# Product keys' layer in another order: similarities and outputs inside the dense part, weights spread two steps ahead, selection begun between the steps

### Which function is being tuned?

```python
inv = rsqrt(mean(x * x, axis=-1, keepdims=True) + EPS)
x_norm = x * inv * norm_w
q = (x_norm @ wq).reshape(B, T, HEADS, 2, DIM_KEY)           # 8 heads, two halves of 128
sim = einsum('bthpd,hkpd->pbthk', q, keys)                   # 64 keys for each half
s1, i1 = top_k(sim[0], 16)
s2, i2 = top_k(sim[1], 16)
all_idx = (i1[..., :, None] * 64 + i2[..., None, :])         # 256 pairs for each head
all_scores = (s1[..., :, None] + s2[..., None, :])
final_scores, pk = top_k(all_scores, 16)
final_idx = take_along_axis(all_idx, pk, axis=-1)
wd, wu = expert_down[final_idx], expert_up[final_idx]        # of 4096 rows, 256 wide
hidden = gelu(einsum('btd,bthkd->bthk', x_norm, wd)) * relu(final_scores)
out = einsum('bthk,bthkd->btd', hidden, wu)
x = x + out
```

### What was edited?

In a group's dense part, each round now holds both tiles' outputs of the group before, the hidden chunks run one round ahead of them, and the next group's four similarities follow rounds 12 to 15. The first tile's turn-over stands after round 11 (round 4 in the first group), the second's after step 2 of the spreading. VectorE makes the one-hot operands of two steps before the first is weighed and stays two ahead, and from step 5 on puts two pieces of the next selection behind each step. Selection is cut into smaller pieces, and one buffer (`wres`) moves.

```diff
-    m.wres = m.rest[:, 512:768].rearrange("p (a n) -> p a n", a=2)
+    m.wres = s0[:, 768:1024].rearrange("p (a n) -> p a n", a=2)
...
-EARLY = [6] * (GROUPS - 1) + [NQ]
-TURN_AFTER = [3] + [12] * (GROUPS - 1)
-AHEAD = (3, 5, 7, 9)
+TURN_FIRST = [4] + [11] * (GROUPS - 1)
+SIMILAR_AT = (12, 13, 14, 15)
+TURN_SECOND = 2
...
 def norms_dve(e, m, s, own, selection):
...
-            next(selection, None)
-            next(selection, None)
+            advance(selection, 32)
...
 def select_dve(e, m, s, own, i):
     def top16(vals, idxs, src, spare):
...
         for g in range(n):
             e.max(vals(g)[:, 0:8], src[:, g, :]).then_inc(*own.up())
             first.append(own.n)
-        yield
+            yield
...
+def advance(work, n):
+    for _ in range(n):
+        next(work, None)
...
 def keyed_pe(e, m, s):
...
-    def burst(g, qs):
-        for q in qs:
-            if g > 0:
-                for n in range(2):
-                    if n or q >= EARLY[g - 1]:
-                        outputs(g - 1, n, q)
-            if g < GROUPS:
-                k, b = NQ * g + q, B_HID + q % 2
...
+    def hidden(g, q):
+        k, b = NQ * g + q, B_HID + q % 2
...
     for g in range(GROUPS):
         i0, i1 = 2 * g, 2 * g + 1
-        burst(g, range(TURN_AFTER[g]))
-        turn_over(i0)
-        burst(g, range(TURN_AFTER[g], NQ))
-        turn_over(i1)
-        out_q = 0
+        hidden(g, 0)
+        hidden(g, 1)
+        for q in range(NQ):
+            if g > 0:
+                for n in range(2):
+                    outputs(g - 1, n, q)
+            if 0 < q < NQ - 1:
+                hidden(g, q + 1)
+            if q == TURN_FIRST[g]:
+                turn_over(i0)
+            if q in SIMILAR_AT and g + 1 < GROUPS:
+                half = SIMILAR_AT.index(q)
+                similar_pe(e, m, s, i0 + 2 + half // 2, half % 2)
         for step in range(2 * NS):
             spread(i0 + step // NS, step % NS)
-            if step in AHEAD and g + 1 < GROUPS:
-                similar_pe(e, m, s, i0 + 2 + AHEAD.index(step) // 2, AHEAD.index(step) % 2)
-            if step > NS:
-                upto_q = EARLY[g] * (step - NS) // (NS - 1)
-                for q in range(out_q, upto_q):
-                    outputs(g, 0, q)
-                out_q = upto_q
-    burst(GROUPS, range(NQ))
+            if step == TURN_SECOND:
+                turn_over(i1)
+    for n in range(2):
+        for q in range(NQ):
+            outputs(GROUPS - 1, n, q)
...
 def keyed_act(e, m, s):
...
-        gelus(g, range(TURN_AFTER[g]))
-        turn_over(i0)
-        gelus(g, range(TURN_AFTER[g], NQ))
+        for q in range(NQ):
+            gelu(g, q)
+            if q == TURN_FIRST[g]:
+                turn_over(i0)
+            if q in SIMILAR_AT and g + 1 < GROUPS:
+                half = SIMILAR_AT.index(q)
+                similar_act(e, m, s, i0 + 2 + half // 2, half % 2)
         turn_over(i0 + 1)
-        if g + 1 < GROUPS:
-            for half in range(4):
-                similar_act(e, m, s, i0 + 2 + half // 2, half % 2)
...
 def keyed_dve(e, m, s, own, selection):
...
+    def beginning(i):
+        yield from rest_parts_dve(e, m, s, own, i)
+        yield
+        spread(i, 0)
+        yield
+        spread(i, 1)
+
     for g in range(GROUPS):
         i0, i1 = 2 * g, 2 * g + 1
-        selection1 = select_dve(e, m, s, own, i1)
-        alternate(selection if g == 0 else select_dve(e, m, s, own, i0), selection1)
-        rest0 = rest_parts_dve(e, m, s, own, i0)
-        alternate(selection1, rest0)
-        alternate(rest0, iter(()))
-        before = None
+        second, begun = select_dve(e, m, s, own, i1), beginning(i0)
+        for kind in selection:
+            if kind == "chain":
+                advance(second, 16)
+        for kind in second:
+            if kind == "chain":
+                next(begun, None)
+        advance(begun, 6)
+        rest = rest_parts_dve(e, m, s, own, i1)
+        if g + 1 < GROUPS:
+            selection = select_dve(e, m, s, own, i0 + 2)
         for step in range(2 * NS):
-            i, k = (i0, i1)[step // NS], step % NS
-            spread(i, k)
-            if step == 2:
-                rest1 = rest_parts_dve(e, m, s, own, i1)
-                if g > 0:
-                    for n in range(2):
-                        next(rest1)
-                        add_out(i0 - 2 + n)
-                alternate(rest1, iter(()))
-            if before:
-                weigh(*before)
-            before = (i, k)
-        weigh(*before)
+            weigh(i0 + step // NS, step % NS)
+            if step + 2 < 2 * NS:
+                spread(i0 + (step + 2) // NS, (step + 2) % NS)
+            if step < 2 and g > 0:
+                add_out(i0 - 2 + step)
+            if TURN_SECOND < step < TURN_SECOND + 3:
+                advance(rest, 2)
+            if step > TURN_SECOND + 2 and g + 1 < GROUPS:
+                advance(selection, 2)
```

More of the change, by code:

```diff
@@ L1437, in top16 @@
             q = e.max_index(idxs(g)[:, 8:16], vals(g)[:, 8:16], spare[:, g, :])
+            if g < n - 1:
+                yield
         q.then_inc(*own.up())
@@ L1562, in outputs @@
         x.then_inc(s[f"out{n}_done"], 1)
-    def burst(g, qs):
-        for q in qs:
-            if g > 0:
-                for n in range(2):
-                    if n or q >= EARLY[g - 1]:
-                        outputs(g - 1, n, q)
-            if g < GROUPS:
-                k, b = NQ * g + q, B_HID + q % 2
[L1572 to L1582, removed]
+    def hidden(g, q):
+        k, b = NQ * g + q, B_HID + q % 2
+        if k == 0:
+            e.wait_ge(s["ld_down"], 16 * SPLIT)
+            e.wait_ge(s["wkey_copied"], 4)
+            e.wait_ge(s["xn_ready"], NT)
+        if k > 1:
+            e.wait_ge(s["gelu_done"], k - 1)
+        for h in range(2):
+            for c in range(KD):
+                x = e.matmul(banks[:, b, h * G2:(h + 1) * G2], m.downT[:, c, (2 * q + h) * P:(2 * q + h + 1) * P],
+                             m.xnT[:, c, g * G2:(g + 1) * G2], start=(c == 0), stop=(c == KD - 1))
+        x.then_inc(s["hid_done"], 1)
     def turn_over(i):
@@ L1604, in keyed_pe, with gelu @@
         i0, i1 = 2 * g, 2 * g + 1
-        burst(g, range(TURN_AFTER[g]))
-        turn_over(i0)
-        burst(g, range(TURN_AFTER[g], NQ))
-        turn_over(i1)
-        out_q = 0
+        hidden(g, 0)
[11 more added lines that the diff above has]
+                similar_pe(e, m, s, i0 + 2 + half // 2, half % 2)
         for step in range(2 * NS):
             spread(i0 + step // NS, step % NS)
-            if step in AHEAD and g + 1 < GROUPS:
-                similar_pe(e, m, s, i0 + 2 + AHEAD.index(step) // 2, AHEAD.index(step) % 2)
-            if step > NS:
-                upto_q = EARLY[g] * (step - NS) // (NS - 1)
-                for q in range(out_q, upto_q):
-                    outputs(g, 0, q)
-                out_q = upto_q
-    burst(GROUPS, range(NQ))
+            if step == TURN_SECOND:
[3 more added lines that the diff above has]
+            outputs(GROUPS - 1, n, q)
 def keyed_act(e, m, s):
     banks = m.banks
[L1625 to L1628, removed]
-            if g > 0:
-                for n in range(2):
[L1631 to L1636, removed]
+    def gelu(g, q):
+        k = NQ * g + q
+        e.wait_ge(s["hid_done"], k + 1)
+        if g > 0:
+            for n in range(2):
+                e.wait_ge(s[f"out{n}_done"], NQ * (g - 1) + q + 1)
+        elif q == 0:
+            e.wait_ge(s["mixed"], 2 * NT)
+        e.activation(m.hid[:, 2 * q:2 * q + 2, :].rearrange("p c t -> p (c t)"), banks[:, B_HID + q % 2, :], ACT.Gelu
+                     ).then_inc(s["gelu_done"], 1)
     def turn_over(i):
@@ L1685, in add_out @@
         e.tensor_tensor(m.x_sb[:, i, :], m.x_sb[:, i, :], banks[:, B_OUT + i % 2, 0:D], ALU.add).then_inc(s["out_added"], 1)
+    def beginning(i):
+        yield from rest_parts_dve(e, m, s, own, i)
+        yield
+        spread(i, 0)
+        yield
+        spread(i, 1)
     for g in range(GROUPS):
         i0, i1 = 2 * g, 2 * g + 1
-        selection1 = select_dve(e, m, s, own, i1)
-        alternate(selection if g == 0 else select_dve(e, m, s, own, i0), selection1)
-        rest0 = rest_parts_dve(e, m, s, own, i0)
-        alternate(selection1, rest0)
-        alternate(rest0, iter(()))
-        before = None
-        for step in range(2 * NS):
-            i, k = (i0, i1)[step // NS], step % NS
-            spread(i, k)
-            if step == 2:
-                rest1 = rest_parts_dve(e, m, s, own, i1)
-                if g > 0:
-                    for n in range(2):
-                        next(rest1)
-                        add_out(i0 - 2 + n)
-                alternate(rest1, iter(()))
-            if before:
-                weigh(*before)
-            before = (i, k)
-        weigh(*before)
+        second, begun = select_dve(e, m, s, own, i1), beginning(i0)
[9 more added lines that the diff above has]
```

(4 more changed lines are left out.)

### What did one profiled run look like?

The page is one execution under the profiler, slowest core; times in us unless marked ns, Lnnn a source line. Parts: engine busy times, 40 slices in busy tenths (PEclk is TensorE's granted clock), DMA queues, the critical chain, the costliest instruction groups (busy, mean ns, idle before and its releaser), DMA issues.

```text
span 2194.2 us, 35767 instructions
## 1 busy us (share of the span) xinstructions
PE 1911.8 (87%) x12508; PEld 1443.0 (66%) x12508; DVE 1337.9 (61%) x5345; ACT 451.1 (21%) x1512; POOL 142.8 (7%) x166
## 2 busy tenths in 40 slices
PE   7868599999649999992699798997998989979899
PEld 3435366666545555561588686786786877868688
DVE  6983422222253333336968859779688697795992
ACT  5872133333221222212301001001010010000100
POOL 0000111111221111104000000000000000000000
PEclk9995699999858999996768759668586696775868
DMA  8000511212281111125100000000000000000000
GB/s 266 11 2 29 180 33 31 73 35 68 86 291 35 33 35 33 33 73 170 58 2 1 6 1 1 6 1 6 2 1 6 1 1 6 1 6 1 1 6 6
DMA packets 57747, 89.69 MB, mean 41 GB/s; under 512 B 6501, under 2 KB 42213, under 8 KB 57190
## 3 DMA queue, kind: packets, MB, share of 16 engines
q1 hardware_dynamic: 50758, 68.80, 9.3%
q0 software_dynamic: 6816, 18.62, 3.0%
HBM read 70.88 MB, written 16.52 MB: 40 GB/s over the span
## 4 chain that ended last, share of the span: by engine, by line
PE 57%; DVE 30%; issue 2%; DMA 1%; POOL 1%; ACT 1%; DVEq 0%; POOLq 0%; ACTq 0%
PE banks L1599 16%; PE banks L1145 9%; PE banks L891 7%; PE banks L873 6%; PE banks L1399 5%; PE banks L1560 4%; DVE hs L1437 3%; DVE hs L1424 3%; PE banks L1183 3%; DVE ht L1427 2%; DVE hs L1419 2%; DVE hs L1432 2%; DVE ybias L1480 2%; DVE weights L1476 2%; DVE ybias L1486 2%
## 5 line engine op out<-in xcount | busy, mean ns | idle before, releaser
L1599 PEld LDWEIGHTS banks<-att 128*128 128x128 bf16 x6144 | 424.4, 154 | 68.6 <-issue 39.4
L1599 PE MATMUL banks<-att 128*128 128x32 bf16 x6144 | 427.1, 251 | 21.8 <-DVE att L1672 21.8
L1560 PE MATMUL banks<-weights 128*128 128x256 f32 x1024 | 311.1, 452 | 0.0
L1560 PEld LDWEIGHTS banks<-weights 128*128 128x128 f32 x1024 | 227.3, 228 | 35.0
L1580 PE MATMUL banks<-weights 128*128 128x256 f32 x1024 | 245.9, 386 | 0.8 <-ACT weights L1319 0.8
L1680 DVE TENSOR_TENSOR weights<-weights,banks 128x512 f32<-128x512 f32 x128 | 87.9, 687 | 224.7 <-PE banks L1599 224.6
L1580 PEld LDWEIGHTS banks<-weights 128*128 128x128 f32 x1024 | 200.6, 196 | 30.6 <-issue 1.2
L1635 ACT ACTIVATE weights<-banks 128x512 f32<-128x512 f32 x128 | 76.4, 597 | 533.1 <-PE banks L1580 533.1
L1670 DVE TENSOR_TENSOR att<-weights,xg 128x2048 bf16<-128x2048 bf16 x128 | 155.9, 1218 | 0.0
L891 PE MATMUL banks<-weights,tokens 128*128 x312 | 145.8, 611 | 0.7 <-DVE tokens L916 0.7
L873 PE MATMUL banks<-weights,ht 128*128 x624 | 142.9, 382 | 2.6 <-ACT ht L957 2.6
(11 more groups left out here) (249 smaller groups left out, 2429.6 us busy)
## 6 DMA issues: line engine op xcount, KB each, us to landing
rows_out<-ys SPq DMA_DIRECT2D x78, 128.0 KB, 1.7
weights<-in_w1T SPq DMA_DIRECT2D x8, 1024.0 KB, 13.6
weights<-in_w2T SPq DMA_DIRECT2D x8, 1024.0 KB, 12.6
weights<-in_W SPq DMA_DIRECT2D x16, 512.0 KB
weights<-in_W SPq DMA_DIRECT2D x8, 1024.0 KB
weights<-in_downT SPq DMA_DIRECT2D x4, 1024.0 KB, 5.2
weights<-in_up SPq DMA_DIRECT2D x4, 1024.0 KB, 5.9
weights<-in_xT SPq DMA_DIRECT2D x4, 512.0 KB, 5.5
```

The lines of the kernel that those rows point to most:

```text
L1560: x = e.matmul(banks[:, B_OUT + n, 0:D], m.hid[:, c, n * P:(n + 1) * P], m.up[:, c, :], start=(c == 0), stop=(c == NC - 1))
L1599: x = e.matmul(banks[:, B_G + n, t * NC:(t + 1) * NC], m.lo[n][:, :, t], m.hw[n][:, part, :, t], start=(part == 0), stop=(part == 2))
```

### How fast was the old version?

| what | value |
|---|---|
| median of 3 runs | 2195.51 us (2190.45 to 2200.77) |
| profiled execution's own time | 2195.46 us |
| its span | 2194.2 us |
| TensorE busy (PE) | 1911.8 us, 87% |
| VectorE busy (DVE) | 1337.9 us, 61% |
| ScalarE busy (ACT) | 451.1 us, 21% |
| mean granted TensorE clock | 0.811 of full speed |

### What was expected?

VectorE's own work, about 116 us a group, was the floor; dense part 62, steps 53, turn-overs and 6 at joints gave 122 us a group. Savings of 138 and perhaps 20 us gave 2040 us, range 2005 to 2085.

### Faster or slower?

New time over old: 0.9297, so faster.

| what | value |
|---|---|
| median after, 4 runs | 2041.96 us (2039.83 to 2042.46) |
| median before beside it, 4 runs | 2196.37 us (2190.45 to 2200.77) |
| ratio after to before | 0.9297, 95% interval 0.9273 to 0.932 |
| span of the profiled execution | 2040.8 us |
| TensorE busy (PE) | 1831.1 us, 90% |

The change is 7% faster. The two spans differ by 153.4 us. TensorE is busy for 81 us less though it executes the same 12508 matmuls; VectorE's busy time is the same within 6 us.

The account below looks back on a forecast made before the run.

Parts of the forecast that it names:

- No engine filled a group: Group of 145.5 us before: TensorE waits 11 us for packs, VectorE 29 us for spread weights.
- the floor: VectorE's own work in a group, about 116 us, taken as the least a group can last.
- Wide matmuls among the steps run at half rate: A similarity takes 3.63 us among steps, should cost 1.7 in the dense part; six rounds of first-tile outputs cost half.
- The packs' wait: TensorE's 11 us a group for the first tile's packs nearly gone, as about 5 us of selection moves into the steps.
- The steps: Two steps take 6.56 us, so 16 bare steps take 53; VectorE's extra pieces fill its gaps there.
- The sum: 122 us a group, 23 less; six full groups save 138 us, first and last together perhaps 20.
- 62 us of dense part: Dense part after the change: 16 rounds of 3.46 us plus four similarities of 1.7, about 62 us.
- the 6 us lost at the joints: Allowance of 6 us a group lost at the joints, added to dense part, steps and turn-overs.
- The way to end slower: Steps leave the clock low, half of every dense part at half rate: 31 us a group, near 2255 us; slower 0.05.

### Why was the prediction right?

The main cause of the result is the place of the wide matmuls. Moved alone into the dense part, with VectorE's program as before, they took the kernel to 2066.49 us, 0.9412 of the time before or some 130 us less, and put back among the steps of the changed kernel they brought it from 2041.96 to 2172.84 us. What is left of the change there, VectorE's new order and smaller moves on TensorE, is worth 1.0%. Among the steps TensorE's clock is granted at half: a similarity put back there took 3.5 us at a granted clock of 0.50, and in the dense part it adds 1.7.

- **No engine filled a group, and the steps were where the wait stood: right.** The forecast held VectorE's own work to be 116 us a group and called it the floor. VectorE was busy for 114.9 us a group before and for 114.3 after. Its wait for spread weights fell from 28.7 of 144.0 us to 7.0 of 121.8, and TensorE's for packs from 10.6 to 2.6. Both engines now nearly fill the group; as long as VectorE's work stays what it is, another order can gain no more than its remaining 7.
- **Wide matmuls among the steps run at half rate: right, and the largest part.** Of the 22.2 us that a group lost, 11.3 are TensorE's busy time for the same matmuls, 8.1 its wait for packs and 2.8 its wait for one-hot operands, which the forecast didn't name. The mean of a similarity's record went from 1054 to 592 ns and the granted clock is 0.50 in bare steps, 0.94 in the dense part. With the similarities alone moved the kernel took 2136.87 us, 60 us less, or 8.6 us a group, where 4 x (3.6 - 1.7) = 7.6 was the forecast's difference: TensorE's busy time fell by 6.3 and its wait for one-hots by 1.8.
- **The packs' wait: right in size, wrong in its reason.** The forecast put the end of TensorE's 11 us wait down to 5 us of selection done in the steps, which by itself would leave 6. The outputs did more: moved alone, VectorE untouched, they took the wait from 10.6 to 6.5 us a group, as six more rounds of the first tile's outputs then stand ahead of the turn-over. Without the selection begun in the steps the changed kernel took 2069.56 us with 5.7 us of the wait; with it 2041.96 us, and 2.6 are left.
- **The steps: right.** 53 us were forecast for 16 bare steps; they take 53.1 with a turn-over among them, and VectorE's extra pieces hold TensorE up nowhere.
- **The sum: 122 us a group forecast, 121.8 measured.** The six full groups, from the second's first Gelu to the last's, gave 133.1 us (138 forecast, from one group of 145.5 us where six averaged 144.0), the first and the last together some 20 (20 forecast). Luck has a part in how close it is: 62 us of dense part and 53 of steps were worked out, but the 6 us lost at the joints between a group's parts were allowed for without a working. The joints took 2.6 us of wait for packs, 2.3 of matmuls at half rate right behind the steps and 1.2 of such matmuls behind the wait.
- **The way to end slower did not happen.** The forecast named a clock that stays low for half of every dense part, at 31 us a group. In the six full groups the first 16 wide records behind the steps took 4.7 to 6.3 us from start to start, where later ones take about 3.45: 2.3 us a group. That is hardly new, for with outputs still among the steps the first 16 had taken 4.9 to 6.3.

### What carries over to other kernels?

Read the granted clock stage by stage, not over the span: the same similarity cost 3.5 us between narrow steps and 1.7 in a dense stretch, and moving it changed neither the work nor the number of instructions. When work can stand in either of two stages, put what scales with the clock where the clock is high, and leave in the low stage only what is no faster there anyway. Then look at whether the moved work also fills a wait: the outputs, moved alone, took 8.1 us off a group, and 4.2 of them were a wait that they filled.

### What did the runs show of the hardware?

The pace of the narrow matmuls was the same at both levels of the granted clock. Two windows of 2 us of bare steps after the change, one at the upper level (just behind a dense part), one at the lower:

```profile
1352.00:1354.00 2.00, 2.00 (x34) 2.00 (x32) 0.00 (x0) 0.00 (x0) 0.00 (x0) 1.00 0.03 8
...
1958.00:1960.00 2.00, 2.00 (x34) 2.00 (x32) 1.47 (x3) 0.00 (x0) 0.00 (x0) 0.50 0.00 0
```

Both hold 34 records of matmuls and 32 of weight loads. This is why the low clock costs the steps themselves nothing and why nearly all of its price fell on the wide matmuls among them and right behind them.

TensorE was recorded as busy for 45.99 of 46.00 us of bare steps, and the clock granted there was 0.50. In that group it rose only some 5 us after wide matmuls had begun again at 1403.93 (0.67 from 1408 to 1410, 1.00 from 1410 to 1414). The Trainium skill's page "TensorE: Matmul & The Clock Gate", section "What's actually happening", says that the array's clock is throttled by default and that a monitor of the engine's recent activity releases it. The two levels and the slow start agree with the trace (0.50 in the steps, 6.36 us for the first 16 records behind them, 3.62 for the next); that an engine busy without a gap stays throttled, as here at 0.50, isn't to be read from that section, and the trace decides.

Two idle times of nearly one length had different prices. These are two waits for packs in the kernel after, in two groups (PE timeline, idle time in brackets):

```profile
1206.67 0.55 PE L1592 MATMUL banks<-ident,hs 128*128 128x128 f32 x3 [2.32 <-DVE hs L1530]
...
1209.59 2.77 PE L1583 MATMUL banks<-weights 128*128 128x256 f32 x8
...
1452.23 0.55 PE L1592 MATMUL banks<-ident,hs 128*128 128x128 f32 x3 [2.23 <-DVE hs L1530]
...
1454.35 1.89 PE L1583 MATMUL banks<-weights 128*128 128x256 f32 x8
```

After 2.32 us of idle time eight records took 2.77 us, and the clock stood at 0.50 from 1209 to 1211; after 2.23 us of it in another group the same eight took 1.89, the full rate. Of the seven waits for packs from the second group on, the five of 2.32 to 3.68 us were each followed by longer matmuls that cost 1.7 to 2.3 us, the two shortest, 2.11 and 2.23, by none. Such losses are one reason why the groups vary, from 120.0 us (1412.13 to 1532.16) to 124.8. Whether the length alone decides was not tried.
